# The last layer's mask of a four-layer graph network, made on VectorE in place of GpSimd, with a remade order of steps

**Profiler page.** One profiled execution on the slowest core, in us unless ns is written; L12 is line 12 of the kernel. 1 busy time (PEld: TensorE's weight loads), 2 busy tenths in 40 slices (PEclk: granted clock), 3 DMA queues, 4 the chain that ended last, 5 costly groups with the idle time before them and its releaser, 6 DMA issues.

```text
span 521.3 us, 9536 instructions
## 1 busy us (share of the span) xinstructions
PE 456.0 (87%) x3255; PEld 389.6 (75%) x3255; DVE 409.6 (79%) x980; ACT 370.5 (71%) x1070; POOL 334.8 (64%) x427
## 2 busy tenths in 40 slices
PE   3989787889999999979989899999999988878553
PEld 3866576878888788868878769788888877767443
DVE  2898997788896899785777987969988786677642
ACT  1586886578788789956777777897879875367551
POOL 2636589874968585775755998647677575751312
PEclk9998999999999999977979999999999996999955
DMA  8456310000102022020110100000000000000000
GB/s 324 166 176 208 122 43 1 23 2 2 62 22 62 21 62 63 22 81 2 41 41 1 43 2 2 22 1 22 23 0 21 3 22 1 2 22 1 21 21 20
DMA packets 12446, 23.41 MB, mean 45 GB/s; under 512 B 1504, under 2 KB 1760, under 8 KB 12384
## 3 DMA queue, kind: packets, MB, share of 16 engines
q1 hardware_dynamic: 11664, 21.24, 12.5%
q10 hardware_dynamic: 720, 1.39, 0.7%
HBM read 18.43 MB, written 4.19 MB: 43 GB/s over the span
## 4 chain that ended last, share of the span: by engine, by line
PE 38%; DVE 26%; ACT 16%; POOL 12%; issue 4%; DMA 3%; SPq 1%; DVEq 0%; ACTq 0%; POOLq 0%
PE own_bank L1080 6%; POOL rstd L812 6%; DVE stats L624 4%; PE odd_bank L1236 4%; PE own_bank L1069 4%; PE own_bank L1236 4%; ACT pr L1009 3%; ACT qT L1009 3%; PE odd_bank L1229 2%; PE own_bank L1191 2%; DVE res L754 2%; DVE h_nmax L766 2%; ACT pr L912 2%; PE own_bank L1087 2%; DMA adj<-adj_in 2%
## 5 line engine op out<-in xcount | busy, mean ns | idle before, releaser
L812 POOL TENSOR_TENSOR rstd<-veps,half_pow 128x4 f32<-128x4 f32 x112 | 119.8, 1070 | 6.4
L808 POOL TENSOR_SCALAR veps<-stats 128x4 f32<-128x4 f32 x80 | 20.2, 253 | 77.1 <-DVE stats L624 76.9
L906 ACT ACTIVATE xT<-own_bank 128x512 f32<-128x512 f32 x80 | 47.4, 605 | 20.5 <-PE own_bank L1069 20.5
L826 POOL TENSOR_SCALAR one_m<-adj 128x512 bf16<-128x512 int32 x16 | 33.7, 2104 | 30.1 <-PE odd_bank L1224 15.7
L1009 ACT ACTIVATE pr<-sc,h_nmax 128x128 f32<-128x128 f32 x128 | 40.9, 397 | 8.3 <-DVE h_nmax L766 7.7
L624 DVE BATCH_NORM_STATS2 stats<-t 128x6 f32<-128x256 f32 x96 | 36.0, 417 | 8.8 <-POOL t L851 8.8
L1009 ACT ACTIVATE qT<-val,h_nmax 128x128 f32<-128x128 f32 x128 | 40.6, 392 | 0.0
L851 POOL TENSOR_TENSOR t<-t,res 128x512 f32<-128x512 f32 x16 | 20.7, 1293 | 28.6 <-DVE t L772 28.5
L1236 PE MATMUL odd_bank<-h,xT 128*128 128x33 f32 x256 | 37.0, 293 | 0.4 <-ACT xT L1013 0.4
L1087 PE MATMUL own_bank<-val,pT 128*128 128x128 f32 x256 | 35.3, 283 | 1.9 <-ACT pT L906 1.9
L1236 PEld LDWEIGHTS odd_bank<-h,xT 128*128 128x128 f32 x256 | 36.0, 216 | 0.9 <-ACT xT L1013 0.5
(11 more groups left out here) (189 smaller groups left out, 1435.8 us busy)
## 6 DMA issues: line engine op xcount, KB each, us to landing
x0T<-xT_in SPq DMA_DIRECT2D x16, 256.0 KB, 3.2
adj<-adj_in SPq DMA_DIRECT2D x16, 256.0 KB, 3.8
x<-x_in SPq DMA_DIRECT2D x16, 256.0 KB, 3.1
scan<-adj_in SPq DMA_DIRECT2D x16, 256.0 KB, 2.9
out<-res SPq DMA_DIRECT2D x16, 256.0 KB, 2.0
work<-weights_in ACTq DMA_DIRECT2D x1, 768.0 KB, 5.6
bias_f<-biases_in ACTq DMA_DIRECT2D x1, 320.0 KB, 7.5
first<-first_in SPq DMA_DIRECT2D x1, 256.0 KB, 3.2
```

The costliest lines, as they stand in the source:

```text
L812: g_.tensor_tensor(rstd[c][:], veps[c][:], half_pow[:], ALU.pow).then_inc(S[norm + "_rstd"], 1)
L826: g_.tensor_scalar(one_m1[c][:], adj[l][:], 1.0, -1.0, ALU.is_equal, ALU.add).then_inc(S["one_mask"], 1)
L906: nc.scalar.activation(dst, src, func, **kw).then_inc(S[name], 1)
```

**Timings so far.**

- median of 3 runs: 522.71 us (522.22 to 526.16)
- the profiled execution: 523.12 us, span 521.3 us
- mean granted TensorE clock: 0.941 of full speed
- busy: TensorE, VectorE, ScalarE, GpSimd: 456.0, 409.6, 370.5, 334.8 us
- chain of waits, by engine: TensorE 38%, VectorE 26%, ScalarE 16%, GpSimd 12%

**Reference program.**

```python
x = _layernorm(x + _L0_gnn_ref(x, adj, W, a))            # graph attention, one head, ELU
x = _layernorm(x + _L1_gnn_ref(x, adj, Wq, Wk, Wv, ...)) # attention, two linear layers, three norms
x = _layernorm(x + _L2_gnn_ref(x, nodemask, adj, ...))   # relational convolution, gated
x = _layernorm(x + _L3_gnn_ref(x, adj, W, b, a))         # graph attention, four heads

# in _L3_gnn_ref
logits = jax.nn.leaky_relu(l_src[:, :, None, :] + l_dst[:, None, :, :], ALPHA)
logits = jnp.where(adj_matrix[..., None] == 1, logits, NEG_INF)
probs = jax.nn.softmax(logits, axis=2)
out = jnp.einsum('bijh,bjhc->bihc', probs, h)
```

**Change tried.** The step `one_mask` moves from GpSimd's list to VectorE's, right after `masks`, with the same operation and the same wait for `h_z`; its own wait for the load goes, since `pos_mask` and `masks` of the same group stand before it on the same engine. All entries of `AT` and `AT_FIRST` are remade, for all engines. Of these, the row of the step itself is shown.

```diff
                 v.tensor_scalar(zero_m[l][:], adj[l][:], 0.0, -1.0, ALU.is_equal, ALU.mult)
                 v.tensor_scalar(one_m[c][:], adj[l][:], 1.0, None, ALU.is_equal).then_inc(S["masks"], 1)
 
+                yield "one_mask"
+                if u.k >= CHAINS:
+                    dve.wait_ge(S["h_z"], PER_GROUP * before(u.k, CHAINS))
+                v.tensor_scalar(one_m1[c][:], adj[l][:], 1.0, -1.0, ALU.is_equal, ALU.add).then_inc(S["one_mask"], 1)
+
                 yield "l0_leaky"
...
             def group(u):
                 c, l = u.c, u.l
-                yield "one_mask"
-                pool.wait_ge(adj_loaded[l], u.loaded)
-                if u.k >= CHAINS:
-                    pool.wait_ge(S["h_z"], PER_GROUP * before(u.k, CHAINS))
-                g_.tensor_scalar(one_m1[c][:], adj[l][:], 1.0, -1.0, ALU.is_equal, ALU.add).then_inc(S["one_mask"], 1)
                 yield "l0_res"
...
-    "one_mask": (4.65, 9.02, 11.64, 14.26, 20.21, 22.18, 112.6, 132.14, 154.92, 174.11, 195.75, 227.51, 257.27, 294.67, 319.84, 338.28),
+    "one_mask": (14.09, 16.64, 18.09, 20.75, 44.01, 56.25, 115.54, 132.06, 144.11, 183.63, 204.01, 231.28, 262.05, 286.95, 303.24, 322.4),
```

More of the change, by code:

```diff
@@ L53 @@
 AT = {
[17 rows of a table removed]
-    "relations": (89.07, 93.24, 117.6, 139.57, 162.97, 197.37, 225.69, 261.55, 291.37, 303.52, 332.39, 355.9, 387.19, 422.13, 428.3, 449.93),
[6 rows of a table removed]
[17 rows of a table added]
+    "relations": (83.34, 94.35, 104.59, 138.99, 153.06, 173.64, 218.91, 246.6, 250.04, 280.6, 319.87, 367.44, 387.74, 400.19, 413.2, 425.26),
[6 rows of a table added]
     "h_z": (
[4 rows of a table removed]
[4 rows of a table added]
     ),
     "h_pTp": (
[4 rows of a table removed]
[4 rows of a table added]
     ),
     "h_pv": (
[4 rows of a table removed]
-    ),
[22 rows of a table removed]
[4 rows of a table added]
+    ),
[22 rows of a table added]
     "h_relu": (
[4 rows of a table removed]
[4 rows of a table added]
     ),
     "h_exp": (
[4 rows of a table removed]
[4 rows of a table added]
     ),
     "h_pT": (
[4 rows of a table removed]
-    ),
-    "pos_mask": (13.21, 14.2, 16.67, 18.86, 27.51, 28.48, 28.86, 42.25, 61.44, 62.01, 134.14, 157.12, 192.2, 194.6, 221.98, 252.31),
@@ L137 @@
-    "masks": (13.54, 14.53, 17.6, 19.79, 45.47, 49.79, 91.76, 108.15, 120.49, 146.77, 178.9, 203.47, 239.7, 269.07, 297.41, 308.43),
[4 rows of a table removed]
-    "na_stats": (32.57, 34.06, 44.02, 60.09, 70.4, 89.83, 155.77, 178.15, 220.03, 224.05, 242.08, 276.73, 290.41, 356.65, 368.9, 386.23),
-    "na_x": (35.41, 37.59, 47.5, 62.98, 75.75, 107.83, 157.99, 180.89, 222.45, 226.87, 245.57, 279.92, 292.63, 358.88, 371.34, 388.45),
[4 rows of a table removed]
-    "nb_stats": (52.93, 54.97, 69.65, 82.28, 107.07, 150.4, 190.85, 215.66, 250.5, 257.58, 280.25, 313.25, 341.83, 382.26, 397.68, 412.77),
@@ L149 @@
-    "nb_x": (55.82, 59.15, 71.92, 87.47, 111.61, 153.46, 193.35, 219.13, 254.08, 259.88, 287.05, 316.19, 344.11, 384.54, 403.05, 416.24),
-    "n1_gated": (62.39, 65, 79.2, 98.9, 123.33, 168.73, 199.32, 231.58, 262.49, 268.48, 296.81, 323.27, 355.29, 395.24, 408.68, 421.44),
-    "nc_stats": (63.32, 65.7, 80.44, 102.75, 127.03, 169.43, 200.63, 232.27, 263.19, 270.35, 298.12, 324.46, 357.41, 395.94, 409.46, 423.33),
-    "nc_x": (66.45, 68.31, 83.88, 106.22, 132.3, 172.19, 202.86, 235.03, 265.79, 273.57, 300.35, 327.88, 360.92, 398.63, 412.11, 425.75),
@@ L153 @@
-    "nd_stats": (71.16, 73.74, 94, 118.35, 141.56, 177.39, 207.44, 241.33, 272.05, 277.49, 312.49, 340.33, 367.55, 404.47, 415.48, 432.42),
-    "nd_x": (74.49, 78.12, 97.82, 122.25, 145.6, 179.62, 212.02, 243.9, 275.52, 282.83, 314.72, 342.59, 370.26, 407.6, 418.16, 435.74),
-    "ne_stats": (77.35, 81.19, 101.99, 126.27, 148.7, 184.56, 214.91, 249.74, 278.25, 286.29, 317.68, 345.74, 373.12, 410.22, 420.68, 439.28),
-    "ne_x": (81.95, 85.4, 105.89, 131.37, 151.94, 190.52, 218.8, 251.97, 281.84, 288.72, 319.92, 348.27, 377.02, 415, 422.91, 441.5),
@@ L157 @@
-    "l2_v": (89.06, 93.23, 117.59, 139.56, 162.96, 197.36, 225.68, 261.54, 291.36, 303.51, 332.38, 355.89, 387.18, 422.12, 428.29, 449.92),
-    "l2_res": (91.05, 95.71, 119.78, 142.93, 166.07, 199.91, 228.91, 265.08, 293.56, 306.78, 335.02, 360.2, 389.75, 424.08, 430.13, 452.38),
-    "nf_stats": (92.48, 97.07, 121.3, 144.84, 167.97, 201.39, 230.82, 267.72, 296.06, 307.67, 336.12, 362.9, 392.26, 424.99, 431.67, 453.27),
-    "nf_x": (94.76, 99.5, 125.26, 147.48, 170.2, 204.7, 233.05, 271.73, 298.88, 311.52, 339.85, 367.22, 394.49, 429.06, 433.89, 456.82),
@@ L161 @@
-    "l3_rhs": (100.84, 108.87, 138.21, 162.12, 182.52, 213.1, 242.85, 281, 304.87, 321.84, 350.28, 375.55, 401.97, 434.43, 441.99, 464.61),
-    "l3_lhs": (101.58, 109.28, 138.63, 162.54, 183.65, 213.52, 243.27, 281.42, 306.14, 322.85, 350.69, 376.2, 402.63, 435.07, 442.6, 465.03),
[4 rows of a table added]
+    ),
+    "pos_mask": (8.01, 15.03, 16.97, 18.42, 21.69, 23.36, 30.34, 41.16, 48.03, 69.16, 140.36, 156.9, 163.03, 204.34, 234.19, 256.09),
+    "masks": (8.34, 15.97, 17.31, 19.48, 43.18, 55.58, 89.41, 100.52, 107.22, 154.85, 167.48, 180.02, 228.86, 255.06, 276.56, 292.71),
@@ new lines @@
+    "one_mask": (14.09, 16.64, 18.09, 20.75, 44.01, 56.25, 115.54, 132.06, 144.11, 183.63, 204.01, 231.28, 262.05, 286.95, 303.24, 322.4),
[4 rows of a table added]
+    "na_stats": (31.88, 37.01, 38.87, 54.92, 66.7, 80.12, 147.51, 161.1, 174.98, 218.24, 244.07, 278, 322.74, 330.55, 340.36, 349.32),
+    "na_x": (34.34, 40.13, 42.72, 58.28, 71.93, 84.08, 150.09, 163.55, 177.05, 221.76, 248.88, 281.43, 325.09, 333.22, 342.93, 351.8),
[4 rows of a table added]
+    "nb_stats": (49.87, 61.11, 65.38, 80.79, 91.03, 122.59, 179.27, 198.83, 213.5, 244.73, 279.93, 314.79, 356.49, 364.9, 369.11, 380.09),
@@ new lines @@
+    "nb_x": (52.42, 63.79, 67.97, 87.53, 95.78, 125.41, 182.09, 201.8, 217.18, 248.54, 282.05, 316.89, 358.59, 368.78, 371.77, 382.98),
+    "n1_gated": (57.68, 70.55, 73.37, 93.74, 103.95, 133.93, 194.34, 215.32, 223.1, 256.87, 292.11, 329.81, 364.3, 373.36, 379.49, 390.28),
+    "nc_stats": (59.21, 71.26, 74.75, 96.11, 105.33, 136.71, 196.76, 216.52, 224.9, 258.43, 293.41, 331.22, 365.56, 374.62, 383.64, 391.96),
+    "nc_x": (62.84, 73.97, 79.39, 100.19, 108.87, 139.72, 200.27, 220.23, 227.93, 261.02, 295.48, 338.67, 370.49, 377.69, 389.14, 396.14),
@@ new lines @@
+    "nd_stats": (66.04, 78.11, 85.28, 111.37, 121.59, 148.17, 204.7, 227.27, 232.29, 264.74, 302.58, 344.63, 373.96, 382.32, 394.88, 400.92),
+    "nd_x": (69.52, 81.68, 92.58, 114.51, 127.47, 151.03, 206.78, 229.56, 234.55, 266.81, 304.65, 347.87, 376.03, 384.9, 397.07, 404.13),
+    "ne_stats": (72.71, 84.62, 95.12, 117.26, 130.8, 154.18, 209.77, 233.04, 237.05, 270.07, 307.47, 350.77, 378.82, 388.47, 399.51, 408.81),
+    "ne_x": (75.5, 87.86, 97.5, 122.25, 137.38, 158.79, 212.92, 238.21, 242.06, 272.52, 312.28, 357.15, 381.09, 391.54, 402.52, 412.72),
@@ new lines @@
+    "l2_v": (83.33, 94.34, 104.58, 138.98, 153.05, 173.63, 218.9, 246.59, 250.03, 280.59, 319.86, 367.43, 387.73, 400.18, 413.19, 425.25),
+    "l2_res": (85.94, 96.78, 106.5, 143.39, 160.36, 176.26, 221.04, 251.61, 252.93, 283.57, 323.6, 369.77, 389.56, 403.41, 416.8, 431.03),
+    "nf_stats": (86.77, 98.93, 108.01, 148.83, 162.36, 177.38, 222.44, 253.65, 254.31, 285.69, 324.43, 371.01, 390.88, 407.56, 419.39, 431.86),
+    "nf_x": (90.11, 103.62, 110.08, 152.15, 165.56, 182.43, 225.56, 255.76, 257.76, 291.58, 327.26, 375.28, 392.95, 409.64, 421.46, 435.21),
@@ L163 @@
+    "l3_rhs": (98.25, 113.24, 126.54, 164.89, 181.19, 203.33, 238.97, 268.58, 270.83, 305.68, 336.7, 380.75, 401.58, 418.72, 434.24, 445.02),
+    "l3_lhs": (98.59, 114.17, 129.11, 165.23, 181.53, 203.67, 240.32, 269.74, 272.1, 306.02, 337.73, 381.98, 401.92, 419.05, 434.87, 446.59),
     "h_leaky": (
[4 rows of a table removed]
[4 rows of a table added]
     ),
     "h_max": (
[4 rows of a table removed]
[4 rows of a table added]
     ),
     "h_rs": (
[4 rows of a table removed]
[4 rows of a table added]
     ),
     "h_out": (
[4 rows of a table removed]
-    ),
-    "ng_stats": (123.92, 137.45, 161.37, 185.91, 206.68, 237.75, 266.96, 302.75, 331.62, 349.52, 374.37, 400.15, 427.1, 455.68, 468.76, 484.57),
@@ L188 @@
-    "ng_x": (127.83, 140.2, 163.61, 189.05, 209.17, 240.42, 269.78, 305.29, 333.92, 351.75, 378.66, 403.38, 430.84, 458.98, 470.99, 486.8),
-    "one_mask": (4.65, 9.02, 11.64, 14.26, 20.21, 22.18, 112.6, 132.14, 154.92, 174.11, 195.75, 227.51, 257.27, 294.67, 319.84, 338.28),
-    "l0_res": (30.64, 32.67, 41.16, 57.18, 67.98, 87.4, 153.61, 175.16, 211.38, 222.19, 240.56, 275.35, 288.65, 352.32, 365.05, 384.47),
-    "na_veps": (33.98, 35.25, 44.91, 60.97, 71.85, 90.72, 156.65, 179.55, 220.92, 225.53, 243.83, 277.96, 291.29, 357.54, 369.79, 387.11),
@@ L192 @@
-    "na_rstd": (34.2, 36.05, 45.13, 61.19, 73.89, 90.94, 156.87, 179.77, 221.14, 225.75, 244.05, 278.18, 291.51, 357.76, 370.01, 387.33),
```

(70 more changed lines are left out.)

**Forecast.** No single engine sets the end; the chain of waits is 38% TensorE, 26% VectorE, 16% ScalarE, 12% GpSimd. Saving 11 to 16 us less 2 to 4 us on VectorE nets about 10: 513 us, range 502 to 523.

**Effect.** New time over old: 0.9591, so faster.

| | before | after |
|---|---|---|
| median | 522.47 us (516.91 to 526.16, 4 runs) | 498.86 us (497.07 to 502.51, 4 runs) |
| profiled execution, span | 523.12, 521.3 us | 497.07, 495.3 us |
| mean granted TensorE clock | 0.941 | 0.968 |

The kernel became faster: the ratio is 0.9591, with a 95% interval of 0.949 to 0.9692. The median fell by 23.6 us, where 10 were forecast.

A forecast was written before the change was run, and what follows sets the result against it.

The forecast's parts named there:

- the term that it had left without a price: All engines' programs: the remade order of steps moves each, for better or worse, by some microseconds no row can price.
- the one that it had added up: GpSimd's masks against VectorE's: 11 to 16 us saved on the path, 2 to 4 us given back, net about 10.
- a third to a half of the 33.7 us: GpSimd: of sixteen masks' 33.7 us, 11 to 16 us saved on the path, mostly through reciprocal roots delayed behind masks.
- TensorE's 65 idle us: TensorE, fullest engine at 456.0 of 521.3 us: its idle 65 us leave room for the net gain of about 10 us.
- 7 us of work: VectorE, 79% busy: sixteen masks at about 0.45 us each add some 7 us.
- give 2 to 4 us back: VectorE: about a quarter to a half of its added 7 us is lost again on the path.
- The rival: VectorE waits for TensorE's old-mask read: 15.7 us plus 7 us outrun the saving, near 530 us; slower by over 1%: 0.17.

**Why the prediction was right in direction and wrong in size.**

**Main cause.** The kernel became faster because of the remade order of steps, not because the mask left GpSimd. With the new order alone, the mask still on GpSimd, the kernel took 502.98 us; with the mask moved and the old order kept, 523.67 us; the kernel before took 521.42 us beside them, and both changes together gave 498.86 us. That the forecast had the direction right was luck: the gain came from the term that it had left without a price, and not from the one that it had added up.

**Where the gain lies.** Somewhat under half is TensorE's clock. Take the span times the share of clock that was not granted as the time lost to the clock. As means over all runs, this loss fell from 27.6 us (19 runs of the kernel before) or 28.7 (25 others) to 18.4 us, by 9 to 10 us, and the rest of the span from 490.9 or 490.6 to 479.1 us, by 11.5 to 12. In the two traces the middle of the run shows the clock's part most plainly: 2258 weight loads in 325 us at a clock of 0.95 before, 2218 in 307 us at 1.00 after, 7.3 and 7.2 per us of full clock. The loss that is left after the change, 15.8 us in its trace, lies almost all in the last 71 us (clock 0.79).

**How the order bears on the clock.** In the old order TensorE stalls for about 3 us at one place. There, in mid-run, around 225 us, it was busy 0.85 of 4 us and then ran at 1.2 GHz for 13 us, 59 matmuls where a run of the same order with the masks cut small, after the same stall, kept 2.4 GHz and did 99. Five pauses put into the kernel after, 12.5 us of waiting in all, cost 20.8 us, of which 15.5 us were clock; this shows that waits of 2.2 to 3.4 us can take the clock in this kernel. The Trainium skill, "TensorE: Matmul & The Clock Gate", section "HAM oscillation — how this bites in real kernels", tells of a kernel whose waits for data bring the half clock back again and again; the trace agrees, 0.50 from 228 to 240 us behind a pause. The same page, section "What's actually happening", says of a kernel's start that how many matmuls run slow differs between runs of one kernel; no run here shows this of the start.

The kernel after has as much idle time of TensorE from 30 to 450 us as the kernel before (37.0 us against 32.9, summed over half microseconds), but in shorter pieces: no 4 us of it have more than 2 us idle, where before three stretches have 2.0, 2.5 and 3.2. It is tempting to call this the reason for the better clock, and it is not shown to be the whole of it. Before the change the half clock also came after 4 us with 1.7 us idle (in these rows stand the stretch, its length, busy time and number of TensorE's matmuls, of its weight loads, and of the work of VectorE, ScalarE and GpSimd, then the granted clock, the DMA share and GB/s):

```profile
264.00:268.00 4.00, 2.33 (x19) 1.80 (x18) 3.28 (x10) 3.76 (x11) 2.11 (x5) 1.00 0.47 131
268.00:275.00 7.00, 7.00 (x31) 6.00 (x31) 4.71 (x11) 4.10 (x11) 2.46 (x3) 0.51 0.00 0
```

The kernel after kept the full clock after 4 us with 1.8 us idle:

```profile
248.00:252.00 4.00, 2.20 (x18) 1.80 (x18) 3.21 (x8) 3.90 (x13) 4.00 (x7) 1.00 0.00 0
252.00:265.00 13.00, 12.81 (x98) 11.27 (x98) 11.06 (x23) 9.35 (x30) 7.74 (x11) 1.00 0.27 83
```

With the new order and the mask left on GpSimd, the clock fell after 4 us in which TensorE was idle for only 0.1 us:

```profile
308.50:312.50 4.00, 3.92 (x33) 3.67 (x34) 3.48 (x8) 4.00 (x15) 2.50 (x4) 1.00 0.00 0
312.50:316.50 4.00, 4.00 (x22) 3.93 (x22) 3.21 (x12) 2.71 (x13) 3.18 (x6) 0.57 0.03 6
```

So idle time alone does not tell where the clock falls, and what in the new order keeps it up stays open.

**The step that failed.** "Saved on the path I estimate a third to a half of the 33.7 us" was the heart of the sum, and it is refuted for the old order: with GpSimd relieved there (301.6 us busy instead of 334.8) the time ratio was 1.005, and with ten of the masks cut to four columns 0.9989. In the trace before, GpSimd's first six masks were followed by 7 us of waiting for other work, and behind three more its next instruction came 0.6 to 4.4 us later, when VectorE released it. Behind the other seven the next instruction did start at once, but the whole chain held only one of these masks, 2.2 us: here a delay on GpSimd was seldom a delay of the end. In the new order, where GpSimd has 26% of the chain, the move is worth some 4 us, by runs that were not made side by side.

**The term that was mis-sized.** The remade order was put at "some microseconds that no row can price". It was worth 18.4 us by the medians (521.42 to 502.98 us), 15.5 us by the ratio (0.9702). A row that could have warned stood on the page of the kernel before: the mean clock of 0.941, and dips to 0.7 in the middle slices, a loss of 30.8 us on a TensorE that has 38% of the chain. The forecast counted TensorE's 65 idle us as room and did not ask what their longest pieces do to the clock behind them.

**VectorE's part.** VectorE was to gain 7 us of work and give 2 to 4 us back. The masks cost 8.0 us (499 ns each), VectorE's busy time rose by 0.8 us as a whole, and in the old order the move neither helped nor hurt. The rival, that VectorE would now stand for TensorE's last read of the old mask, is refuted: in the kernel after VectorE stands idle for 0.0 us ahead of the mask.

**What stays open.** The larger part of the gain, 11.5 to 12 us, is not clock, and its place is not shown. By 117 us the kernel after has done 705 weight loads, the kernel before 639, the new order with the mask on GpSimd 680. But this lead is not simply kept: with the time lost to the clock taken out, the kernel after leads by 7.6 us at the 700th load, by 2.9 at the 2500th and by 10.8 at the last, so that the end has a part in it as well as the start. A kernel with the new order only in its first 120 planned us had the lead (699 loads) and lost it where the two orders meet, 521.88 us in all; the converse took 519.58 us. That the start, or the end, alone would be worth it is not shown. Which of the moved steps helps the clock was not tried.

**What to carry to other kernels.**

When an engine's order is a table, a change that moves one instruction and remakes the table is two changes; run each with the other held before either gets the credit. Where the granted clock dips in mid-run, read the time lost to it (span times one minus the clock) ahead of any sum by busy time, and look at what stands in front of the dips. A wait of TensorE of 2 to 3 us can cost more than its own length; whether many short gaps are cheaper than one long gap of the same sum was not tested by itself.

**What the runs showed that was not expected.**

One kernel's time spreads over 14 us from run to run (513.12 to 526.75 us, 25 runs of the kernel before), and most of it goes with the clock: with the time lost to the clock taken out, the span stays within 488.1 to 494.4 us.

At half clock TensorE reads as 100% busy (13.00 of 13 us with 59 matmuls), so its busy time fell by 14.2 us (456.0 to 441.8) with the order remade and no work removed, as the mean clock rose from 0.941 to 0.962. A higher busy share of TensorE is no sign of more work done.

An int32 comparison of 128 x 512 into bf16 took 2104 ns on GpSimd and 499 ns on VectorE in the mean. GpSimd took 4.2 times as long, and still the place of the step was worth little.
